# A second, constant product per item on TensorE in a graph network's gather and scatter stages

### Which function is being tuned?

```python
x = x + segment_sum(edge_weight[:, None] * layernorm(x)[dst], src)     # message stage
x = x + moe(layernorm(x))                                              # 8 experts, top 2, 256 -> 1024 -> 256
h = layernorm(x)                                                       # two graph convolutions:
h = relu(segment_sum((h * dout**-0.5 @ W1)[src], dst) * din**-0.5 + b1)
h = segment_sum((h * dout**-0.5 @ W2)[src], dst) * din**-0.5 + b2
x = x + layernorm(h) * gamma + beta
xn = layernorm(x); x = x + xn + ffn_on_top_half(xn)
```

### What does the change do?

After each item's real product TensorE makes one more fp32 product of constant operands, with no wait ahead of it and no semaphore behind it: identity by ones, 128 x 128, in the message stage, and identity by the experts' bias rows, 128 x 256, in the convolutions. It is written to bank 7, which nothing reads in these stages. The convolutions' real products rotate over 7 banks in place of 8, and their wait for VectorE's sums moves by one item to fit. Real operands, results and transfers are as before.

```diff
@@ VectorE, the sums of a convolution
                     acc = ACCf[:, bass.ds(offs[i % 4], D + 1)]
-                    v.tensor_tensor(acc, acc, ps[i % 8][:, 0:D + 1], ALU.add).then_inc(z(f"{tag}_add"), 1)
+                    v.tensor_tensor(acc, acc, ps[i % 7][:, 0:D + 1], ALU.add).then_inc(z(f"{tag}_add"), 1)
@@ TensorE, message_body
                     pe.matmul(ps[3 + u % 2][:, 0:D], OHT[:, u % 2, :], XNf[:, bass.ds(offs[u % 4], D)],
                               start=True, stop=True).then_inc(z("m_mm"), 1)
+                    pe.matmul(ps[7][:, 0:P], IDENT[:], ONES[:], start=True, stop=True)
@@ TensorE, item_products (called for p1 and for p2)
                     pe.wait_ge(z(f"ring_dma{u}"), 16 * (i // U + 1) + BEFORE[tag])
-                    if i >= 8:
-                        pe.wait_ge(z(f"{tag}_add"), i - 7)
-                    pe.matmul(ps[i % 8][:, 0:D + 1], OHP[:, i % (2 * OHN), :], G[:, u, 0:D + 1], start=True, stop=True
+                    if i >= 7:
+                        pe.wait_ge(z(f"{tag}_add"), i - 6)
+                    pe.matmul(ps[i % 7][:, 0:D + 1], OHP[:, i % (2 * OHN), :], G[:, u, 0:D + 1], start=True, stop=True
                               ).then_inc(z(f"{tag}_mm"), 1)
+                    pe.matmul(ps[7][:, 0:D], IDENT[:], B2B[:, 0:D], start=True, stop=True)
```

### What does the profiler show before the change?

One profiled execution on the slowest core, in us unless ns is written; L12 is line 12 of the kernel. 1 busy time (PEld: TensorE's weight loads), 2 busy tenths in 40 slices (PEclk: granted clock), 3 DMA queues, 4 the chain that ended last, 5 costly groups with the idle time before them and its releaser, 6 DMA issues.

```text
span 6306.4 us, 73915 instructions
## 1 busy us (share of the span) xinstructions
PE 4239.5 (67%) x15739; PEld 2930.3 (46%) x15740; DVE 2987.6 (47%) x11320; ACT 1079.7 (17%) x3235; POOL 3039.4 (48%) x2966
## 2 busy tenths in 40 slices
PE   1677767777799679999935555555666555665458
PEld 0444444444577558888813323333433322333347
DVE  7555555555677851111144444444544444444751
ACT  4333333333100262222210000000200000000321
POOL 0555555555300103333346666666466666666413
PEclk9776676777899779999956666667866677666769
DMA  2122222222588634444343333333233333333212
GB/s 73 69 73 73 75 73 74 75 72 75 158 260 259 187 115 109 111 111 111 94 147 91 92 91 93 93 91 92 73 94 93 91 93 91 93 92 92 70 40 33
DMA packets 302349, 629.32 MB, mean 100 GB/s; under 512 B 58755, under 2 KB 140036, under 8 KB 301967
## 3 DMA queue, kind: packets, MB, share of 16 engines
q0 software_dynamic: 153728, 378.30, 20.6%
q1 hardware_dynamic: 114958, 186.80, 9.6%
q10 hardware_dynamic: 33408, 61.31, 3.1%
HBM read 459.51 MB, written 174.51 MB: 101 GB/s over the span
## 4 chain that ended last, share of the span: by engine, by line
PE 18%; DVE 11%; another core or an unknown queue 11%; issue 5%; DVEq 3%; DMA 1%; ACT 1%; SPq 0%; POOL 0%; POOLq 0%; ACTq 0%
PE bank L1529 13%; DVE reg_b L1111 7%; DVEq L258 3%; DVE reg_a L1096 2%; PE bank L1484 1%; PE bank L1495 1%; PE bank L1456 1%; DVEq L1111 1%; DVE small L739 0%; DVE work L1258 0%; DMA conv_rows<-work 0%; PE bank L1517 0%; DVE work L1292 0%; ACT reg_b L597 0%
## 5 line engine op out<-in xcount | busy, mean ns | idle before, releaser
L1529 PE MATMUL bank<-work,reg_a 128*128 128x257 f32 x3520 | 1436.6, 548 | 1189.9 <-DVE reg_a L1096 848.7
L531 POOL DMA_INDIRECT work<-conv_rows,tables x1760 | 1670.0, 949 | 970.6 <-issue 396.5
L1529 PEld LDWEIGHTS bank<-work,reg_a 128*128 128x128 f32 x3520 | 794.2, 258 | 1832.2 <-DVE reg_a L1096 1220.8
L1111 DVE TENSOR_TENSOR reg_b<-reg_b,bank 128x257 f32 x1760 | 744.5, 423 | 1154.1 <-remote 667.9
L488 POOL DMA_INDIRECT messages<-work,small x880 | 858.8, 976 | 671.3 <-ACT work L630 238.8
L1421 PE MATMUL bank<-reg_b,work 128*128 x1760 | 885.7, 598 | 4.3 <-ACT work L620 0.3
L1096 DVE TENSOR_SCALAR reg_a<-iota,tables 128x128 f32<-128x128 f32 x1760 | 533.5, 303 | 274.0 <-issue 194.9
L630 ACT COPY work<-bank 128x256 f32<-128x256 f32 x880 | 329.3, 374 | 894.7 <-PE bank L1421 524.2
L1437 PE MATMUL bank<-work,reg_b 128*128 128x257 f32 x1856 | 437.1, 388 | 50.3 <-DVE reg_b L996 50.3
L1400 PE MATMUL bank<-small,trib 128*128 128x49 bf16 x1761 | 230.1, 215 | 328.8 <-DVE small L965 294.8
L1400 PEld LDWEIGHTS bank<-small,trib 128*128 128x128 bf16 x1761 | 198.3, 127 | 509.1 <-DVE small L965 360.2
(11 more groups left out here) (293 smaller groups left out, 4566.2 us busy)
## 6 DMA issues: line engine op xcount, KB each, us to landing
work<-messages SPq DMA_DIRECT2D x232, 258.0 KB, 3.1
work<-messages ACTq DMA_DIRECT2D x232, 258.0 KB, 3.2
reg_a<-in_L_ffn_W_dram SPq DMA_DIRECT2D x56, 1024.0 KB, 5.3
work<-conv_rows,tables POOLq DMA_INDIRECT x1760
messages<-work,small POOLq DMA_INDIRECT x880
conv_rows<-work SPq DMA_DIRECT2D x14, 896.0 KB, 4.1
reg_b<-in_L_ffn_W_dram SPq DMA_DIRECT2D x8, 1024.0 KB, 11.9
residual_rows<-reg_a SPq DMA_DIRECT2D x7, 896.0 KB, 4.1
```

The costliest lines, as they stand in the source:

```text
L531: g.indirect_dma_start(G[:, u, 0:D], None, table, bass.IndirectOffsetOnAxis(ap=SRCI[:, i:i + 1], axis=0)).then_inc(z(f"ring_dma{u}"), 16)
L1111: v.tensor_tensor(acc, acc, ps[i % 8][:, 0:D + 1], ALU.add).then_inc(z(f"{tag}_add"), 1)
L1529: pe.matmul(ps[i % 8][:, 0:D + 1], OHP[:, i % (2 * OHN), :], G[:, u, 0:D + 1], start=True, stop=True).then_inc(z(f"{tag}_mm"), 1)
```

### How fast was the old version?

| | before |
|---|---|
| median of 3 runs | 6317.36 us |
| profiled execution: time / span of its core | 6308.31 / 6306.4 us |
| TensorE busy (matmuls) | 4239.5 us, 67% |
| VectorE busy | 2987.6 us, 47% |
| ScalarE busy | 1079.7 us, 17% |
| GpSimd busy | 3039.4 us, 48% |
| mean DMA traffic | 100 GB/s |

### Faster or slower?

The kernel now needs 1.1% more time.

The changed kernel takes 6384.35 us (median of 6 runs, 6377.72 to 6395.53) against 6316.88 us before: a ratio of 1.0107, 95% interval 1.0094 to 1.012, so 67 us slower. The profiled execution took 6389.65 us, with a span of 6387.8 us.

The account below looks back on a forecast made before the run. The prediction took GpSimd and the DMA ring to set the pace in both stages, TensorE close behind. It added 0 for the message stage and 68 us (88 less 20) for the convolutions: 6317 + 68 = 6385 us, range 6230 to 6520 us.

Parts of the forecast that it names:

- 68 us for the convolutions: Convolutions: net cost forecast, 88 us for slow items less some 20 us for waits that a faster clock shortens.
- Message stage, forecast 0: Message stage: the added product's cost over 880 items was counted as 0.
- the product would fill time that TensorE waits anyway: Message stage: the product adds roughly 0.3 us at 2.4 GHz, 0.5 us at 1.2 GHz, less than the ring wait.
- a faster clock would give back the rest: Message stage: whatever the product delays, a clock that stays up gives back, leaving 0 for 880 items.
- Convolutions, forecast 88 less 20 us: Convolutions: mean item 1.48 us against 1.43 us, 0.05 x 1760 = 88 us, less some 20 us for shortened waits.
- a fifth of the items at the low clock: Convolutions: a fifth of the items take 2.46 us, as the clock falls in gaps and a burst's first items are slow.
- 0.62 us per item: Convolutions: TensorE's time per item at the high clock before, from four items in 2.48 us; doubled to 1.24 us.
- transfers land in bursts with gaps: Convolutions: transfers come in bursts with gaps between, so the clock still falls and the first items of a burst are slow.
- What the clock gave back: Convolutions: some 20 us from waits that a faster clock shortens; message stage: whatever the product delays.
- The way to be faster, priced at 6210 us: All three stages: TensorE stays at 2.4 GHz, rings turn faster, about 0.04 us an item over 2640 items; chance of faster 0.32.

### Why was the prediction right in the sum and wrong in its terms?

The forecast was 6385 us, slower with 58%; measured were 6384 us and a ratio of 1.0107. The direction was forecast rightly; that the sum came out is luck, by two errors of opposite sign. It was: nothing for the message stage, 68 us for the convolutions. Measured in the two profiled executions: 38 us and 43 us. By the medians, which differ by 67 us: 33 us and 35 us, with a kernel that has the product in the convolutions alone in between.

**The main cause.** The change adds 4 TensorE instructions per item (two weight loads, two passes), and the stages pay by the number of instructions they run per item (or of their records in the profile, which no run tells apart), not for TensorE's time. Shown by: with half the columns the kernel took 6383.1 us, as with all of them, and with twice the columns in the same number of instructions a convolution still took 1278 us, though TensorE was 92% busy and its clock full; the same columns in twice the instructions took 6488.5 us, in half of them 6351.0 us; and small copies on ScalarE, idle there before (four asked for per item, 3.5 made in the time of one), with nothing added on TensorE, brought a convolution to 1278 us from 1257 us, as the change did. What the added instructions do in the convolutions is seen in the traces: completion reports of products (the steps of TensorE's semaphore) come late, several in a row, the next sum over 2.5 us after the one before, and with them VectorE's sums, the one-hot matrices behind them and the ring's slots are late. A bout of such reports started every 17 items before and every 12 items with 4 instructions more, of either engine. Instructions added on VectorE or GpSimd were not tried.

**Message stage, forecast 0, measured +38 us.** The step that failed is that the product would fill time that TensorE waits anyway, and a faster clock would give back the rest. The clock did rise (0.70 to 0.85), the real product's passes got shorter (601 to 498 ns), and the stage still took 1520 us for 1482. The columns are a small part of it: with 64 in place of 128 it took 1514 us. With a single-pass product of 128 columns, 2 instructions, it took 1494 us, with 8 instructions 1569 to 1580 us. That the cost goes through late reports was followed item by item in the convolutions only; here it was not.

**Convolutions, forecast 88 less 20 us, measured +43 us.** The sign was right, the mechanism wrong. The forecast had each item occupy TensorE for 1.24 us at 2.4 GHz and 2.46 us at 1.2 GHz, a fifth of the items at the low clock. Two steps of it fail. The size: 0.62 us per item was read from a burst of four items in which VectorE set the pace (its sums start 0.62 us apart there); with the change one product starts 0.43 us behind the other, 0.86 us for both at the high clock and 1.71 us at the low one. With these the forecast's own sum gives 1.03 us an item, well under the 1.43 us that an item took before, and no cost at all. (From its own figures the excess is 0.054 us an item, 95 us; it was rounded to 0.05, 88 us.) And the mechanism: an item's mean of 1.45 us doesn't change when TensorE's share of that time goes from 0.68 busy (128 columns, clock 0.76) to 0.92 (512 columns, clock 1.00), so its occupancy isn't a term of the sum at these sizes. That transfers land in bursts with gaps, as the forecast took the idle stretches to be, is not so either: before the change a gather's packets were through 1.5 us after its issue, and the products they feed started 7 to 17 us after the gather's start. GpSimd's idle time that the profile puts down to "remote" (62.9 us of 700 in the first convolution before) is a wait for TensorE's semaphore, the only one that the kernel has a gather wait for; where a bout was followed item by item, what came late was the report.

**What the clock gave back.** The forecast took 20 us for it in the convolutions, and in the message stage whatever the product delays. No run shows any gain: with the clock at 1.00 a convolution took 1278 us, with ScalarE's instructions and the clock at 0.69 also 1278 us.

**The way to be faster, priced at 6210 us.** The forecast's strongest other way was that TensorE stays at 2.4 GHz and the rings turn faster by 0.04 us an item. With twice the columns the clock was at 1.00 all through the convolutions, and they took 1279 and 1278 us for 1257 and 1258: the rings didn't turn faster.

**The bank.** One bank fewer costs nothing: 7 banks without the product gave 6319.6 us, ratio 1.0004 (0.9995 to 1.0014). The forecast had left it out rightly.

What stays open is what the instructions of two engines share. From the start of one bout to that of the next (first convolution, medians) the traces hold about as many records of all engines together, sequencers included, wherever 0 or 4 instructions were added: 174 before (17 items) and 169 to 175 with 4 more on either engine (12 items). With 2 more they are 147 and with 8 more 134, so it is not one constant. The Trainium skill, "NOTIFIC — the notification-queue block", section on overflow, says that the block's internal pipeline holds its producers back rather than lose a record, and that this path can throttle an engine. That would fit a cost by recorded instructions of any engine, and reports held back and then released together. The medians, 6384 us after and 6317 us before, show the step too, but they don't decide it: each of their executions has a granted clock on record, and none is known to have run without records. It is a guess, not a finding, and with it stays open how much of the cost a kernel pays that nobody records.

### What carries over to other kernels?

Before paying for a warmer TensorE clock, ask whether TensorE's time sets the pace at all: here a clock from 0.68 to 1.00 bought nothing, since the items waited for reports and ring slots. Where many small items go through several engines, count instructions per item on every engine, idle ones too, and try fewer and larger ones; in recorded executions they were what cost time here. A cost that stays the same when the work's size is halved and doubled points to the count, and splitting the same size into more instructions tests it. And when a wait is put down to "remote", match the k-th producer with the k-th consumer in the timeline: it tells a late transfer from a late report.

### What was not expected of the hardware?

- In the bout that was followed, a product's completion reached the engines that wait for it up to 14 us after the end in the records, in steps of 4.2 to 4.9 us, and then five reports came within 0.2 us. Bouts are in the traces of all the kernels here: every 17 items (24 us) in a convolution of before, every 12 with 2 or 4 instructions more, every 7 with 8 more.
- Copies of 128 x 8 on an otherwise idle ScalarE, 3.5 an item, cost a convolution as much as a second fp32 product of 256 columns per item on TensorE: 21 us.
- TensorE's clock went up with the columns of one constant fp32 product per item: 0.68, 0.76, 0.84 and 1.00 with 0, 128, 256 and 512 of them in the convolutions; the stage's time did not follow the clock.
